# A fused attention and expert kernel: a new order of shared-bank users and score pairs in the first stage, and output gates worked out in the value part

## The chip, the core and the metric

The kernel runs on one core of one Trainium2 chip. The metric is the device time in microseconds of one launch, as the median of several runs. The core has TensorE (PE, with its weight loads shown as PEld), VectorE (DVE), ScalarE (ACT), GpSimd (POOL) and SyncE (SP, which here issues every DMA). PSUM has eight banks of 128 x 512 fp32.

## The reference, cut to what matters

For 16 batches of 112 tokens of width 256:

```
x = x + xcond(layernorm(x), ctx, ctx, tau, delta)   # 16 heads of 16, 375 context keys
x = x + ffn(layernorm(x))
# xcond: scores = q k^T * tau + delta, / sqrt(16); softmax; @ v; @ Wo + bo
# ffn: 8 heads, 8 experts per head
gate_v = get_sel(x, sel_v_w); gate_o = get_sel(x, sel_o_w)   # [b, s, head, expert]
v   = sum over experts of (x @ v_w[head, expert]) * gate_v
ctx = softmax(q k^T / sqrt(128)) @ v
out = sum over head, expert of (ctx * gate_o) @ o_w[head, expert]
# get_sel: sigmoid of logits, top 2 of 8 experts, divided by their sum, * route_scale
```

Both gates come from the same normed x. The output gates are not used before the last stage.

## The kernel before, in words

Four stages run one after the other; each engine has its own instruction list, and counting semaphores join them.

**The first stage** (cross_block, about 0 to 441 us of the span) handles one batch per step of 12 units, with batch b in its softmax, b + 1 in its maxima, b + 2 in its projections, b - 1 in its output. Every unit has one transposed score product (`scores_t`, L694). At the units listed in S_AT stands one of the eight score pairs of b + 1 (`scores`, L667): two matmuls into banks 0 and 1, which DVE reduces to row maxima (`maximum`, L536, a_nm). There is one set of these two banks, so each pair waits for the maximum before it. After pairs 3 and 7 DVE copies the maxima (L541, a_nmd), PE transposes them (`max_transpose`, L683), ACT and DVE make a high and a low part (L387; `max_low`, L476, a_mx), and SP sends them by two small DMAs into the stacked queries (L226, `maxima`). `scores_t` of units 0 to 5 wait for the first, those of 6 to 11 for the second. Bank 4 is shared by transposes of x, of the attention output (a_af), of the second norm (a_x) and of the maxima, and by the query projection; their waits on each other's readers fix their order.

**The value part** (attend_block, to about 790 us) has 14 blocks of 128 tokens with 16 units each. A unit is six matmuls of 512 columns (L1268) for four experts, into one of seven banks. ACT multiplies the first expert by its gate (L1001), DVE adds the other three (L1127, three a unit), in pairs of units; `halves_sum` (L1133) ends a block. The gates come in groups of up to four blocks: logits on PE (L1252) into bank 7, copies and an exponential on ACT, then 19 small DVE instructions (L1069 to L1098) with a wait after nearly each. They are cut in three pieces (`first_choice`, `second_choice`, `sum_chosen` with `set_gates`), placed after units n = 10, 12 and 14 of the block ahead. The logits of the output gates are copied aside (b_lgo).

**The pair part** (to about 985 us) handles two batches at a time: projections to queries and keys (L1285, copied by DVE L1149), scores (L1301), maxima (L1140, L1143), exponentials on ACT, reciprocal (L1155), a multiplication on POOL (L953), transposes (L1310), a copy (L1162) and the product with v (L1320). Output gates are worked out between these on DVE, transposed by PE (L1328, bank 4), copied by DVE (L1169) and stored. Beside it each of the first six pairs splits an expert weight (L957 on POOL).

**The output part** multiplies by the gates and by the expert weights; the change does not touch it.

Of the kernel before, what the change touches and what calls it, by code (L numbers as in the profile page):

```python
# [35 lines left out]
S_AT = (1, 2, 4, 5, 7, 8, 10, 11)  # L36
# [12 lines left out]
LG_AT = 9  # L49
# [55 lines left out]
def cross_block(nc, t, dr):  # L105
# [5 lines left out]
    with ExitStack() as ctx:  # L111
# [9 lines left out]
        for n in plain:  # L121
# [34 lines left out]
            "wk_in", "wq_in", "wv_in", "wo_in", "small_in", "w_hi", "w_lo", "d_q", "d_hi", "d_lo", "d_out", "tau", "consts", "keep", "zeros0", "zeros1", "zeros2", "v_ones", "fixed", "blank",  # L156
# [16 lines left out]
        def _(sp):  # L173
# [32 lines left out]
            def fixed_rows(b):  # L206

                sp.dma_start(kst[b][ROW_M:ROW_M + 4].bitcast(F32), spread(dscr[2:6, 0, :], 1, HALF)).then_inc(s["fixed"], 16)
                for half in range(2):
                    r = 64 * half + ROW_D  # L210
                    sp.dma_start(qst[b][r:r + 2, :, S * half:S * half + S].bitcast(F32), spread(dscr[2:4, 0, 0:S], 1, HALF)).then_inc(s["fixed"], 16)
# [144 lines left out]
        def _(act):  # L356
# [57 lines left out]
            def step(b):  # L414
                for u in range(UN):
                    if u == 0 and has(b - 2):
                        x2_high(b - 2)
                    if has(b):
                        softmax(b, u)
                    if u == 1 and has(b + 2):  # L420
                        k_high(b + 2, 0)
                        x_copy(b + 2)
# [4 lines left out]
                    if u == 4 and has(b):  # L427
                        max_high(b, 1)
# [20 lines left out]
        def _(dve):  # L449
# [93 lines left out]
            def step(b):  # L543
                for u in range(UN):
                    if u == 0 and has(b - 2):
# [3 lines left out]
                    if u == 1 and has(b + 2):  # L549
                        k_low(b + 2, 0)  # L550
# [4 lines left out]
                    if u == 4 and has(b):  # L555
                        max_low(b, 1)
# [38 lines left out]
        def _(pe):  # L595
# [16 lines left out]
            def x_transpose(b):  # L612
# [3 lines left out]
                if has(b - 2):  # L616
                    pe.wait_ge(s["m_lo"], 2 * (b - 2) + 1)
# [39 lines left out]
            def scores(b, g):  # L657
# [6 lines left out]
                if b < 3 and g == 0:  # L664
                    pe.wait_ge(s["fixed"], 48 * b + 48)
# [5 lines left out]
            def max_transpose(b, n):  # L671
                pe.wait_ge(s["mxd"], 2 * b + n + 1)
                if n and has(b + 2):
                    pe.wait_ge(s["qf"], 2 * (b + 2) + 2)
                elif n:
                    pe.wait_ge(s["x2_lo"], b - 1)
# [62 lines left out]
            def x2_transpose(b):  # L739
                pe.wait_ge(s["x2"], b + 1)  # L740
                pe.wait_ge(s["at"], b + 1)
                if has(b + 2):
                    pe.wait_ge(s["m_lo"], 2 * (b + 2) + 1)
                transposed(x2).then_inc(s["x2T"], 1)

            def step(b):
                for u in range(UN):
                    if has(b):
                        scores_t(b, u)
                    if u == 0 and has(b + 2):  # L750
# [13 lines left out]
                    if u == 3 and has(b):  # L764
                        max_transpose(b, 1)
# [13 lines left out]
                    if u == 11 and has(b - 1):  # L779
                        x2_transpose(b - 1)  # L780
# [5 lines left out]
def attend_block(nc, t, dr):  # L786

    with ExitStack() as ctx:
# [9 lines left out]
        lgo = sb("lgo", [128, NTB, H, E])  # L798
        x2a = [sb(f"x2a{i}", [128, 2, KD, 2, S], F32R) for i in range(2)]
        G = GB * H  # L800
# [853 lines left out]
```

## Time and profile before

| | us |
|---|---|
| median of 3 runs | 1324.24 (1319.38 to 1330.01) |
| profiled execution, device time | 1318.26 |
| its span | 1316.5 |
| first stage, 0 to 441 | 441 |
| between, to the first released bank | 27.6 |
| value part | 321.4 |
| pair part | 195 |
| output part | 331.5 |

Busy shares over the span are PE 86%, DVE 71%, ACT 35%, POOL 15%; the mean granted clock of TensorE is 0.945 of full speed. Since the stages have different limits, they are read one by one. In a row of the trace a bracket gives the engine's idle time just before the instruction and what ended it.

### The profile page before, as it was taken

To read this page: it belongs to the slowest core of one execution; us is meant where nothing else is said; L and a number is where in the kernel's file an instruction comes from. 1 tells how busy PE (TensorE), PEld (TensorE's weight loads), DVE (VectorE), ACT (ScalarE), POOL (GpSimd) and SP (SyncE) were. 2 spreads that over 40 slices of the span, in tenths; PEclk is the share of its full clock that TensorE was granted. 3 is DMA by queue.
4 is the path that set the end of the run, shared out by engine and by line. 5 is a ranking of instruction groups with operands and counts; after the bars stand their busy time and mean duration, and the time that the engine had idled before them with its cause. 6 is when DMAs were issued, how large, how long until landed. Compare 5 with 4: busy or idle time off the path is not lost. (4 is left out here: it accounts for less than half of the span.)

```text
span 1316.5 us, 21925 instructions
## 1 busy us (share of the span) xinstructions
PE 1133.0 (86%) x7682; PEld 971.0 (74%) x7682; DVE 938.6 (71%) x2020; ACT 457.9 (35%) x1124; POOL 194.8 (15%) x177
## 2 busy tenths in 40 slices
PE   3668877788776679999999998889959999999998
PEld 2566766676665467887887888888947888888887
DVE  4646666666663278778658666777748899898897
ACT  1233434434333132322222222434334344344443
POOL 4222232322312130000000001323212000000000
PEclk9778988988997789999999999999989999999999
DMA  6656675676651431100100004356538756656753
GB/s 122 118 94 107 141 115 104 133 120 130 114 95 33 151 106 49 45 28 25 48 25 18 31 17 132 110 160 180 161 91 277 230 194 228 219 200 219 239 200 104
DMA packets 169911, 161.63 MB, mean 123 GB/s; under 512 B 61132, under 2 KB 162208, under 8 KB 169824
## 3 DMA queue, kind: packets, MB, share of 16 engines
q1 hardware_dynamic: 169824, 160.50, 47.1%
q8 instruction: 52, 0.85, 0.3%
q14 instruction: 35, 0.29, 0.1%
HBM read 113.71 MB, written 22.53 MB: 103 GB/s over the span
## 5 line engine op out<-in xcount | busy, mean ns | idle before, releaser
L1529 PE MATMUL ps<-c_ow,c_wh 128*128 (+1 forms) x896 | 316.4, 398 | 14.2 <-DVE c_wl L1484 14.2
L1127 DVE SCALAR_TENSOR_TENSOR b_acc<-ps,b_gate,b_acc 128x128 f32<-128x128 f32 x672 | 189.3, 344 | 86.6 <-ACT b_acc L1001 85.4
L1530 PE MATMUL ps<-c_ow,c_wl 128*128 (+1 forms) x896 | 251.0, 280 | 0.0
L536 DVE TENSOR_REDUCE a_nm<-ps 112x2 f32<-112x750 f32 x128 | 119.8, 936 | 131.3 <-PE ps L667 129.3
L1529 PEld LDWEIGHTS ps<-c_ow,c_wh 128*128 128x128 f32 x896 | 169.0, 189 | 56.8 <-issue 12.9
L1268 PE MATMUL ps<-v_hi,b_x2r 128*128 128x512 f32 x560 | 184.4, 401 | 19.0 <-DVE b_acc L1127 11.6
L1468 ACT CAST c_wh<-ps 128x512 fp32r<-128x512 f32 x224 | 131.4, 588 | 190.4 <-DVE ps L1490 161.2
L412 ACT ACTIVATE a_pf<-ps 125x448 f32<-125x448 f32 x192 | 102.0, 540 | 213.5 <-PE ps L694 213.0
L1530 PEld LDWEIGHTS ps<-c_ow,c_wl 128*128 128x128 f32 x896 | 169.6, 189 | 0.0
L1490 DVE TENSOR_TENSOR ps<-c_cx,c_gb 128x512 f32<-128x512 f32 x224 | 153.1, 706 | 21.0 <-DMA c_gb<-gscr 14.1
L1484 DVE TENSOR_TENSOR c_wl<-ps,c_wh 128x512 fp32r<-128x512 f32 x224 | 153.9, 688 | 16.9 <-ACT c_wh L1468 8.1
L1001 ACT ACTIVATE b_acc<-ps,b_gate 128x128 f32<-128x128 f32 x224 | 80.2, 371 | 239.9 <-PE ps L1268 205.7
L1268 PEld LDWEIGHTS ps<-v_hi,b_x2r 128*128 128x128 f32 x560 | 106.8, 191 | 46.4 <-DVE b_acc L1127 13.3
L694 PE MATMUL ps<-a_qst,a_kst 128*125 128x224 f32 x384 | 86.9, 318 | 43.2 <-DMA a_qst<-a_mx 42.9
L1268 PE MATMUL ps<-v_lo,b_x2r 128*128 128x512 f32 x280 | 111.9, 400 | 0.0
L1268 PE MATMUL ps<-b_late_hi,b_x2r 128*128 128x512 f32 x336 | 110.2, 395 | 0.0
L694 PEld LDWEIGHTS ps<-a_qst,a_kst 128*125 128x125 f32 x384 | 65.1, 203 | 56.8 <-issue 49.3
L667 PE MATMUL ps<-a_kst,a_qst 114*112 114x376 f32 x256 | 71.7, 362 | 34.7 <-DVE a_nm L536 33.6
L953 POOL TENSOR_TENSOR b_att<-b_att,b_rden 112x896 f32<-112x896 f32 x16 | 27.1, 1697 | 435.9 <-DVE b_rden L1155 435.9
L1285 PE MATMUL ps<-b_x2a,b_qk_hi 128*128 128x224 f32 x512 | 89.3, 278 | 0.0
L1285 PE MATMUL ps<-b_x2a,b_qk_lo 128*128 128x224 f32 x256 | 73.7, 288 | 6.4 <-DVE b_qk L1149 6.3
L1285 PEld LDWEIGHTS ps<-b_x2a,b_qk_hi 128*128 128x128 f32 x512 | 79.1, 195 | 0.0
(154 smaller groups left out, 1748.8 us busy)
## 6 DMA issues: line engine op xcount, KB each, us to landing
c_gb<-gscr SPq DMA_DIRECT2D x56, 1024.0 KB, 5.1
a_kst<-a_kh SPq DMA_DIRECT2D x64, 188.0 KB
c_ow_full<-in_ow SPq DMA_DIRECT2D x8, 1024.0 KB, 7.6
vscr<-b_acc SPq DMA_DIRECT2D x14, 512.0 KB, 2.6
b_vb<-vscr SPq DMA_DIRECT2D x16, 448.0 KB, 4.7
cscr<-b_cs SPq DMA_DIRECT2D x32, 224.0 KB, 2.5
c_cx<-cscr SPq DMA_DIRECT2D x7, 1024.0 KB, 5.8
a_cst<-in_ctxT SPq DMA_DIRECT2D x16, 376.0 KB, 4.2
```

The lines of the kernel that those rows point to most:

```text
L412: a.activation(pf[n % RING][:], PS[0:KC, 2 + n % 2, 0:4 * S], ACT.Exp).then_inc(s["p"], 1)
L536: v.tensor_reduce(nm[:, n, :, g % QUAD], PS[0:S, 0:2, 0:SK], AX.X, ALU.max, negate=True).then_inc(s["mx"], 1)
L694: m = mm(PS[0:KC, 2 + n % 2, j * 2 * S:(j + 1) * 2 * S], kst[b % 3][:, i, KC * c:KC * c + KC], qst[b % 3][:, i], start=True, stop=True)
L1001: a.activation(acc[i % 2][:, half, h], PS[:, bank(i, n), 0:P], ACT.Copy, scale=gate[:, H * (i - V_GROUPS[group(i)][0]) + h, e:e + 1]).then ...
L1127: v.scalar_tensor_tensor(out=acc[i % 2][:, half, h], in0=PS[:, bank(i, n), k * P:(k + 1) * P], scalar=gate[:, H * (i - V_GROUPS[group(i)][ ...
L1268: m = mm(PS[:, bank(i, n)], x2r[:, i % X2_RING, l, k], expert_columns(r, k, h, half * 512), start=(c == 0), stop=(c == 5))
L1285: ins = mm(PS[:, m % 2, 2 * j * S:2 * (j + 1) * S], l[:, k, c], x2a[p % 2][:, r, k], start=(n == 0), stop=(n == 5))
L1468: a.copy(wh[q][:], w[q]).then_inc(s["w_hi"], 1)
L1484: v.tensor_tensor(wl[q][:], w[q], wh[q][:].bitcast(F32), ALU.subtract).then_inc(s["w_lo"], 1)
L1490: v.tensor_tensor(w[q], spread(cx[slot][:, h], 1, 2), gb[odd][:, 2 * q:2 * q + 2], ALU.mult).then_inc(s["w"], 1)
L1529: mm(PS[:, 4 + 2 * slot + i], wh[q][:, e, r], ow[:, he], start=(first and e == 0), stop=False, skip_group_check=True)
L1530: m = mm(PS[:, 4 + 2 * slot + i, 0:D], wl[q][:, e, r], ow[:, he, 0], start=False, stop=False, skip_group_check=True)
```

## The change

In the first stage the score pairs stand at units 1, 2, 3, 4, 6, 7, 8, 10 where they stood at 1, 2, 4, 5, 7, 8, 10, 11. The second transpose of the maxima moves from unit 3 to unit 0, that of the second norm from unit 11 to unit 0 of the next step, and the readers of bank 4 on ACT and DVE and the DMAs on SP move with them; `weighted` now stands ahead of `x_transpose`. Constant rows get a semaphore for each batch.

In the other part the output gates are worked out in blocks 2, 3, 7 and 11 of the value part, from a buffer of two groups, into a tile of their own (b_gate_o); PE transposes them in the block after, into bank 7, and ACT copies them. The value gates of groups 2 and 3 start after unit 2 of the block ahead, where they started after unit 10. The first logits stand ahead of the first unit, and the selection weights are loaded ahead of x. Nothing of the gates is left in the pair part. The second pair of x tiles is loaded later, since the transposed gates use its place.

```diff
-S_AT = (1, 2, 4, 5, 7, 8, 10, 11)
+S_AT = (1, 2, 3, 4, 6, 7, 8, 10)
-V_GROUPS = ((0, 2), (2, 6), (6, 10), (10, 14))
-O_GROUPS = ((0, 4), (4, 8), (8, 12), (12, 14))
+GROUPS = ((0, 2), (2, 6), (6, 10), (10, 14))
+V_TURN = (0, 1, 4, 6)
+O_TURN = (2, 3, 5, 7)
+O_BLOCK = (2, 3, 7, 11)
 # SP, first stage
+                if has(b):
+                    maxima(b, 1)
+                if has(b + 2):
+                    stack_k(b + 2, 0)
                 if has(b - 2):
                     store_x2(b - 2)
-                if has(b + 2):
-                    stack_k(b + 2, 0)
-                if has(b):
-                    maxima(b, 1)
 # PE, first stage
             def attention_transpose(b):
                 pe.wait_ge(s["af"], b + 1)
-                if has(b + 1):
-                    pe.wait_ge(s["m_lo"], 2 * (b + 1) + 2)
-                else:
+                if has(b + 3):
+                    pe.wait_ge(s["qf"], 2 * (b + 3) + 2)
+                elif b:
                     pe.wait_ge(s["x2_lo"], b)
...
                     if has(b):
                         scores_t(b, u)
+                    if u == 0 and has(b):
+                        max_transpose(b, 1)
                     if u == 0 and has(b + 2):
                         k_project(b + 2, 0)
+                    if u == 0 and has(b - 2):
+                        x2_transpose(b - 2)
                     if u in S_AT and has(b + 1):
                         scores(b + 1, S_AT.index(u))
+                    if u == 1 and has(b - 1):
+                        weighted(b - 1, 1)
                     if u == 1 and has(b + 2):
                         x_transpose(b + 2)
-                    if u == 1 and has(b - 1):
-                        weighted(b - 1, 1)
...
-                    if u == 3 and has(b):
-                        max_transpose(b, 1)
...
-                    if u == 11 and has(b - 1):
-                        x2_transpose(b - 1)
 # DVE, value part
                 if opens(i + 1) and i:
                     g = group(i + 1)
-                    if n == NU - 6:
-                        dve.wait_ge(s["ex"], g + 1)
-                        first_choice(v_size(g), v_logit(g))
+                    if n == logits_at(g) + 1:
+                        dve.wait_ge(s["ex"], V_TURN[g] + 1)
+                        first_choice(size(g), v_logit(g))
...
+                if i in O_BLOCK:
+                    g = O_BLOCK.index(i)
+                    if n == 2:
+                        dve.wait_ge(s["ex"], O_TURN[g] + 1)
+                        first_choice(size(g), o_logit(g))
+                    if n == 6:
+                        second_choice(size(g), o_logit(g))
+                    if n == 10:
+                        sum_chosen(size(g))
+                        if g:
+                            dve.wait_ge(s["gTp"], g)
+                        set_gates(size(g), gate_o, "gate_o")
 # DVE, pair part
-                if p and o_group(p - 1) is not None:
-                    gates_across(o_group(p - 1))
...
-                    if m == 3 and p in (1, 3, 5):
-                        second_choice(o_size(p // 2), o_logit(p // 2))
...
 # PE, value part
+            logits(0)
             for i, n in order:
                 unit(i, n)
-                if i == 0 and n == 2:
-                    logits(0)
-                if n == LG_AT and opens(i + 1):
+                if opens(i + 1) and i and n == logits_at(group(i + 1)):
                     logits(group(i + 1))
+                if i - 1 in O_BLOCK and n == 2:
+                    gate_transposes(O_BLOCK.index(i - 1))
...
-                if o_group(p) is not None:
-                    gate_transposes(o_group(p))
```

PE in the first stage, from the transposes of a_od in unit 3 to `scores_t` of unit 6, before:

```order
L719 MATMUL ps<-ident,a_od 112x128 [waits a_x1,a_od]
L683 MATMUL ps<-ident,a_nmd 16x112 [waits a_qf,a_mxd]
L694 MATMUL ps<-a_qst,a_kst 125x224 [waits a_p]
L667 MATMUL ps<-a_kst,a_qst 112x376 [waits a_mx]
L694 MATMUL ps<-a_qst,a_kst 125x224 [waits a_p]
L667 MATMUL ps<-a_kst,a_qst 112x376 [waits a_mx]
L609 MATMUL ps<-ident,a_af 128x112 [waits a_m_lo,a_af]
L694 MATMUL ps<-a_qst,a_kst 125x224 [waits a_m_in1,a_p]
```

and with the change:

```order
L719 MATMUL ps<-ident,a_od 112x128 [waits a_x1,a_od]
L694 MATMUL ps<-a_qst,a_kst 125x224 [waits a_p]
L669 MATMUL ps<-a_kst,a_qst 112x376 [waits a_mx]
L694 MATMUL ps<-a_qst,a_kst 125x224 [waits a_p]
L611 MATMUL ps<-ident,a_af 128x112 [waits a_qf,a_af]
L694 MATMUL ps<-a_qst,a_kst 125x224 [waits a_m_in1,a_p]
L669 MATMUL ps<-a_kst,a_qst 112x376 [waits a_mx]
```

The transpose of a_nmd is gone from here, and one score pair less stands between it and the transpose of a_af. The pair in unit 4 is pair 3, which a copy on DVE follows.

DVE at the same place with the change:

```order
L488 TENSOR_SCALAR a_qf<-ps,a_bq,a_tau 128x112
L538 TENSOR_REDUCE a_nm<-ps 112x2 [waits a_sc]
L543 COPY a_nmd<-a_nm 112x16 [waits a_mx,a_mT]
L509 RECIPROCAL a_rs<-ps 112x16 [waits a_aT,a_oT]
L511 TENSOR_TENSOR a_af<-ps,a_rs 112x256 [waits a_rs]
L471 SCALAR_TENSOR_TENSOR a_kl<-ps,a_bk,a_kh 128x376 [waits a_k_hi]
```

The maximum of pair 3 and its copy now stand ahead of the two instructions that make a_af; the maximum ahead of them before was that of pair 2, without a copy.

DVE in the value part, block 3, after its first two pairs of units, with the change (b_acc is the accumulated value):

```order
L1135 SCALAR_TENSOR_TENSOR b_acc<-ps,b_gate,b_acc 128x128 [waits b_acc] x4
L1084 TENSOR_SCALAR b_ex<-b_ex 128x256 [waits b_ex]
L1085 TENSOR_REDUCE b_gm<-b_lgo 128x32
L1086 TENSOR_TENSOR b_ea<-b_lgo,b_gm 128x256 [waits b_gs]
L1087 RECIPROCAL b_ex<-b_ex 128x256 [waits b_gs]
L1088 TENSOR_TENSOR b_eb<-b_ea,b_rank 128x256 [waits b_gs]
L1089 TENSOR_REDUCE b_gm<-b_eb 128x32 [waits b_gs]
L1090 TENSOR_TENSOR b_oh<-b_eb,b_gm 128x256 [waits b_gs]
L1175 TENSOR_TENSOR b_qk_lo<-b_qk_lo_full,b_qk_hi 128x1024 [waits b_qkw_hi,b_gs]
L1135 SCALAR_TENSOR_TENSOR b_acc<-ps,b_gate,b_acc 128x128 [waits b_v0] x2
```

Of these only L1175 (L1174 before) stood here; the seven rows on b_lgo came from the pair part.

## Rows read from the trace of the kernel before

**Rows 1.** Value part, pair part: busy us and count of each engine, clock, DMA share, GB/s.

```profile
468.60:790.00 321.40, 317.10 (x1398) 256.43 (x1398) 233.35 (x742) 87.82 (x235) 9.20 (x2) 0.99 0.10 33
790.00:985.00 195.00, 166.00 (x1398) 159.77 (x1398) 136.64 (x257) 73.02 (x298) 54.40 (x22) 0.95 0.50 140
```

**Rows 2.** PE, transpose of the second norm, two of 11: start, length, what, [idle before].

```profile
132.03 0.41 PE L609 MATMUL ps<-ident,a_x 112*128 112x112 f32 x2 [0.64 <-DVE a_x L527]
...
370.44 0.41 PE L609 MATMUL ps<-ident,a_x 112*128 112x112 f32 x2 [0.63 <-DVE a_x L527]
```

**Rows 3.** PE in one step of the first stage.

```profile
258.50 0.51 PE L667 MATMUL ps<-a_kst,a_qst 114*112 114x376 f32 x2
...
260.04 0.60 PE L667 MATMUL ps<-a_kst,a_qst 114*112 114x376 f32 x2 [0.82 <-DVE a_nm L536]
260.98 0.38 PE L609 MATMUL ps<-ident,a_af 112*128 112x112 f32 x2 [0.34 <-DVE a_mx L476]
263.45 0.46 PE L694 MATMUL ps<-a_qst,a_kst 128*125 128x224 f32 x2 [2.09 <-DMA a_qst<-a_mx]
...
272.00 0.60 PE L667 MATMUL ps<-a_kst,a_qst 114*112 114x376 f32 x2 [0.40 <-DVE a_nm L536]
...
273.63 0.60 PE L667 MATMUL ps<-a_kst,a_qst 114*112 114x376 f32 x2 [0.82 <-DVE a_nm L536]
274.87 0.41 PE L609 MATMUL ps<-ident,a_x 112*128 112x112 f32 x2 [0.64 <-DVE a_x L527]
275.10 0.45 PE L694 MATMUL ps<-a_qst,a_kst 128*125 128x224 f32 x2
```

**Rows 4.** DVE in the same step.

```profile
260.18 0.42 DVE L509 TENSOR_TENSOR a_af<-ps,a_rs 112x256 f32<-112x256 f32 x1
...
262.30 1.07 DVE L541 COPY a_nmd<-a_nm 112x16 f32<-112x16 f32 x1
...
272.19 0.31 DVE L476 SCALAR_TENSOR_TENSOR a_mx<-a_mr,a_keep_hi,ps 16x112 fp32r<-16x112 f32 x1
```

**Rows 5.** POOL in the same step.

```profile
261.81 1.53 POOL L316 TENSOR_TENSOR v_lo<-v_lo_full,v_hi 128x640 fp32r<-128x640 f32 x1
```

**Rows 6.** Part of that step, columns as in Rows 1.

```profile
263.00:268.00 5.00, 4.55 (x22) 4.26 (x22) 1.04 (x5) 0.78 (x2) 0.90 (x2) 0.66 0.98 127
```

**Rows 7.** PE at the start of the value part.

```profile
448.35 0.79 PE L1268 MATMUL ps<-v_hi,b_x2r 128*128 128x512 f32 x1 [7.40 <-DMA b_x2r<-x2scr]
...
454.12 0.22 PE L1252 MATMUL ps<-b_sel_hi,b_x2r 128*128 128x128 f32 x1
...
468.58 0.80 PE L1268 MATMUL ps<-v_hi,b_x2r 128*128 128x512 f32 x1 [7.36 <-DVE b_acc L1127]
```

**Rows 8.** DVE in the three pieces of a gate group: busy us, clock, DMA share, GB/s.

```profile
504.25:508.50 4.25, 4.05 (x8) 1.00 0.00 0
510.07:512.78 2.71, 2.53 (x7) 1.00 0.36 85
514.36:516.80 2.44, 2.27 (x8) 1.00 0.03 7
```

**Rows 9.** DVE in the value part, a steady pair of units.

```profile
480.67 1.75 DVE L1127 SCALAR_TENSOR_TENSOR b_acc<-ps,b_gate,b_acc 128x128 f32<-128x128 f32 x6 [1.05 <-ACT b_acc L1001]
```

**Rows 10.** PE behind that gate group.

```profile
519.30 0.50 PE L1268 MATMUL ps<-v_hi,b_x2r 128*128 128x512 f32 x1 [1.40 <-DVE b_acc L1127]
```

**Rows 11.** PE in the pair part.

```profile
865.68 3.40 PE L1301 MATMUL ps<-b_qk 128*112 128x112 f32 x32 [1.67 <-DVE b_qk L1149]
...
890.68 0.63 PE L1328 MATMUL ps<-ident,b_gate 128*64 128x128 f32 x4 [1.15 <-DVE b_gate L1098]
```

**Rows 12.** DVE at the start of that pair.

```profile
867.42 4.01 DVE L1143 TENSOR_SCALAR b_nms<-b_nm 112x4 f32<-112x4 f32 x1
```

**Rows 13.** POOL at the same time.

```profile
866.86 4.55 POOL L957 TENSOR_TENSOR c_ow<-c_ow_full,c_ow 128x2048 fp32r<-128x2048 f32 x1
```

**Rows 14.** PE ahead of the last pair.

```profile
960.95 0.64 PE L1328 MATMUL ps<-ident,b_gate 128*64 128x128 f32 x2 [4.38 <-DVE b_gate L1098]
```

More of the change, by code:

```diff
@@ L544, in step @@
                 for u in range(UN):
+                    if u == 0 and has(b):
+                        max_low(b, 1)
+                    if u == 0 and has(b + 2):
+                        k_low(b + 2, 0)
                     if u == 0 and has(b - 2):
@@ L672, in max_transpose @@
                 pe.wait_ge(s["mxd"], 2 * b + n + 1)
[L673 to L676, printed above, removed]
+                if n:
+                    pe.wait_ge(s["m_lo"], 2 * b + 1)
                 elif has(b - 2):
@@ L830, in group @@
         def group(i):
-            return next(g for g, (lo, hi) in enumerate(V_GROUPS) if lo <= i < hi)
+            return next(g for g, (lo, hi) in enumerate(GROUPS) if lo <= i < hi)
         def opens(i):
-            return i < NTB and V_GROUPS[group(i)][0] == i
+            return i < NTB and GROUPS[group(i)][0] == i
         order = [(i, n) for i, n0 in ((0, 0), (1, 0), (0, NU // 2), (1, NU // 2)) for n in range(n0, n0 + NU // 2)]
@@ L849, in projected, with size, logits_at @@
             return place[i, NU - 1] + 1
-        def o_group(p):
-            return {1: 0, 3: 1, 5: 2, 6: 3}.get(p)
+        def size(g):
+            return GROUPS[g][1] - GROUPS[g][0]
+        def logits_at(g):
+            return 9 if g == 1 else 1
         @block.sync
@@ L912, in _ @@
                     store_values(i - 1)
+                if i - 1 in O_BLOCK:
+                    store_gates(O_BLOCK.index(i - 1))
+            sp.wait_ge(s["gT_out"], 16 * len(GROUPS))
+            load_pair(1)
             store_values(NTB - 1)
@@ L990, in logits, with o_logits, gates_across @@
                 a.activation(ex[:, 0:H * n].rearrange("p (b h) e -> p b (h e)", b=n), both[:, :, 0], ACT.Exp, scale=-1.0).then_inc(s["ex"], 1)
-                a.copy(lgo[:, lo:hi].rearrange("p b h e -> p b (h e)"), both[:, :, 1]).then_inc(s["lg"], 1)
+                a.copy(lgo[:, g % 2, 0:H * n].rearrange("p (b h) e -> p b (h e)", b=n), both[:, :, 1]).then_inc(s["lg"], 1)
+            def o_logits(g):
+                act.wait_ge(s["lg"], 2 * max(g, 1) + 2)
+                if g == 1:
+                    act.wait_ge(s["gate_o"], 1)
+                else:
+                    act.wait_ge(s["gate"], max(g, 1) + 1)
+                a.activation(ex[:, 0:H * size(g)], lgo[:, g % 2, 0:H * size(g)], ACT.Exp, scale=-1.0).then_inc(s["ex"], 1)
+            def gates_across(g):
+                act.wait_ge(s["gTp"], g + 1)
+                if g:
+                    act.wait_ge(s["gT_out"], 16 * g)
+                a.copy(gT[:, 0:TB * size(g)], PS[0:H * E, 7, 0:TB * size(g)]).then_inc(s["gT"], 1)
             def first(i, n):
@@ L1034, in _ @@
                     late_high(2)
-                if n == LG_AT + 1 and opens(i + 1):
+                if opens(i + 1) and i and n == logits_at(group(i + 1)) + 1:
                     logits(group(i + 1))
+                if i in O_BLOCK and n == 1:
+                    o_logits(O_BLOCK.index(i))
+                if i - 1 in O_BLOCK and n == 4:
+                    gates_across(O_BLOCK.index(i - 1))
                 if n == 12 and 2 <= i < 2 + N_QKW:
@@ L1180, in _ @@
             dve.wait_ge(s["ex"], 1)
-            first_choice(v_size(0), v_logit(0))
-            second_choice(v_size(0), v_logit(0))
-            sum_chosen(v_size(0))
-            set_gates(v_size(0))
+            first_choice(size(0), v_logit(0))
+            second_choice(size(0), v_logit(0))
+            sum_chosen(size(0))
+            set_gates(size(0), gate, "gate")
             for i, n in order[::2]:
@@ L1294, in scores @@
                     pe.wait_ge(s["exp"], H * (b - 1))
-                p = (b - 3) // 2
-                if b % 2 and p >= 0 and o_group(p) is not None:
-                    pe.wait_ge(s["gT"], o_group(p) + 1)
                 for i in range(2):
@@ L1360, in _ @@
                 context(2 * p)
-                if o_group(p) is not None:
-                    gate_transposes(o_group(p))
             transposes(B - 1)
```

127 lines of the change are left out of this document (47 added, 80 removed).

## The prediction

> **What bounds the kernel now.** I read the busy time by stage first, then PE's rows in one stage after another, since PE is the engine that the ends of the first three stages follow. The output part has the same instructions before and after, so it is left as it is.
>
> The value part is PE's: 317.1 of 321.4 us busy at clock 0.99, with DVE at 233.4 [rows 1]. The pair part is PE's less clearly, 166.0 of 195 us. The reader should see there that the gaps of PE end on DVE [rows 11, 14]. The first stage is nobody's: its steps take (370.44 - 132.03) / 10 = 23.84 us on the mean [rows 2], and PE waits six times in each.
>
> **The first stage, part by part.** In the step shown the six waits are 0.82, 0.34, 2.09, 0.40, 0.82 and 0.64, together 5.11 us [rows 3]. Besides, TensorE stood at the lower of its levels (1.2 GHz, not 2.4) in most of a stretch of 5 us at mean clock 0.66, right after the 3.25 us of the first three waits within 4.2 us; 5 x 0.34 = 1.7 us went there [rows 6]. I cut the step in two at unit 7.
>
> *Second half, unit 7 to the next step's first product.* That product needs the first maxima sent by DMA. The low part ends at 272.19 + 0.31 = 272.50, and the product starts at 275.10, 2.60 us later [rows 3, 4]. In the order rows and the code DVE's list from the score pair of unit 7 to this low part keeps its members: a maximum, the values, the residual and statistics, a maximum, the last values, the low part. So this half keeps its length, about 7.7 us (estimate from the same step), although PE has less to do in it. The waits of 0.40, 0.82 and 0.64 are not saved: they turn into a wait for this DMA. This is the step of my reasoning on which most hangs.
>
> *First half.* The waits of 0.82, 0.34 and 2.09 go, since the second maxima are sent at the step's start and their 2.60 us lie beside the key projection: -3.25. Two pieces of PE work come in from the other half: the two transposes of the second norm, 275.10 - 274.87 = 0.23, and one score pair, at most 0.51 and by its spacing some 0.4. What is late next is the attention transpose. It waits for a_af on DVE, which now stands behind the maximum and the copy of pair 3 in unit 4. Between the issue of the pair ahead of a_af and its end the trace has 258.50 to 260.18 + 0.42 = 260.60, 2.10 us [rows 3, 4]. The copy adds 1.07 if it is held up as here, and nothing at the other end. So 2.1 to 3.2 us, of which PE fills 260.04 - 0.82 - 258.50 = 0.72 with work of its own: a new wait of 1.4 to 2.5. I take 2.1, a little over the middle, since the only row there is of this copy is the long one. A wait of 0.3 (estimate: the high and low parts, 0.23 and 0.31, and hand-overs, less the 1.0 of key projection) stands ahead of the second norm's transposes. Sum: -3.25 + 0.23 + 0.4 + 2.1 + 0.3 = -0.2 us a step, bounds -0.9 and +0.2.
>
> The clock: PE's idle time in the second half grows from 1.86 to about 3.0 us, nearly in one piece. A stretch like that, 3.25 in 4.2, was followed by the lower level; so I expect it at the start of each step instead of its middle, at the same 1.7 us. For 15 steps: **-3 us**. Bounds: +2.0 a step with a second slow stretch behind the wait of 2.1 (up to +30), and -1.5 a step where the slow stretch falls mostly on waiting (-23).
>
> The copy moves 112 x 16 elements, and its 1.07 us end with POOL's v_lo: 262.30 + 1.07 = 263.37 and 261.81 + 1.53 = 263.34 [rows 4, 5]. At its new place POOL has the three instructions ahead of v_lo, back to back. The Trainium skill, page SBUF — State Buffer, section SBUF: two separate sides, says that VectorE (in a two-port mode) and GpSimd hold a shared port pair for a whole instruction, and that the other is blocked. The rows agree with it for the copy. By it the copy is held up in every step.
>
> Worked out from the rows, a copy held up in every step makes the wait 2.5 in place of 2.1: 15 x (-0.2 + 0.4) = +3 us for the stage in place of -3.
>
> **The value part.** (a) Start. The logits began at 454.12 behind three units that began at 448.35, 5.77 us [rows 7]. Now they come first, but x arrives behind the selection weights (about 1.3 us, two issues) and at the lower level. I take 3.7 of 5.8 us. PE waits 7.36 us there for the first gates, so the whole of it counts: -3.7 (bounds -2 and -5). (b) Value gates of groups 2 and 3 had 9.40 us in three pieces two units apart [rows 8], and PE waited 1.40 behind each [rows 10]. With the first piece ten units earlier this goes: 2 x -1.4 = -2.8. (c) The output gates: 9.4 us for three groups and about 6 for the half-size one come to DVE. A steady pair of units leaves DVE 1.05 us [rows 9]. The group of rows 8 left DVE 9.4 - 2 x 1.05 = 7.3 us behind for a wait of 1.4, so PE's lead bears 4.8 (five banks of 1.4 less the pair's own time) to 5.9. In its three pieces four units apart an output group puts DVE behind by 4.25 - 1.05 = 3.2, then 3.2 - 1.05 + 2.71 - 1.05 = 3.8, then 3.8 - 1.05 + 2.44 - 1.05 = 4.1: hidden by the banks. Without that lead it would be 4 x 1.4 or more. Blocks 2 and 3 follow directly on group 1 of the value gates, and a weight split of 1.2 us stands there too; I put +1.2 for them. (d) Fourteen transposes move here, 0.5 us for four: +1.9. The ACT copies that replace DVE's lie in idle time of ACT, which is busy 87.8 of 321.4 us. Sum: -3.7 - 2.8 + 1.2 + 1.9 = **-3.4 us**, bounds -7 and +8.
>
> **The pair part.** What goes on PE: three waits of 1.67 us like the one at 865.68, where the copy of the last projection stood behind `first_choice`; three times 1.15 and 0.5 us of transposes as at 890.68, and a wait of 0.54 ahead of it; the last one, 4.38 and 0.5 [rows 11, 14]; and about 2.6 us of lower clock that followed those 4.38 us. Together 5.0 + 6.6 + 4.9 + 2.6 = 19. Against it stands POOL's weight split: 4.55 us from 866.86, and a DVE instruction of 112 x 4 elements beside it takes 4.01 us [rows 12, 13], which delays the exponentials and everything after. It comes from a load that SP issues in the pair before, and not from the gates, so it stays. In three of six pairs the overlap was only 2 to 3 us long. With shorter pairs it may be full in all, which takes back 3 x 3.2 = 9.6 (the difference of an odd and an even pair without their gates). Between -19 and -9.5, which are equally near, I take **-13 us**.
>
> **Sum.** -3 - 3.4 - 13 = -19.4, against the profiled execution's 1318.26: 1298.9. That execution lies under the three runs' median, 1324.24, at the low end of their spread; I add 4 and predict 1303 as the median.
>
> **Rivals.** *The slow stretch is absorbed* (0.17): it falls on the waits of both halves, -23 in the first stage. For it: nothing of the chain moved to unit 0 needs PE at once. Against it: the row after the 3.25 us shows dense matmuls at 0.66. Time 1283. *The pair part is paced by load, split and multiplication on POOL* (0.17): the 4 us collision in every pair, and ACT late behind the weight copy; gain of 5 there, 1312. *DVE sets the value part in blocks with gates* (0.10): if the lead bears less than 4.1 us, each of four output groups costs PE 2 to 3 us: +10, 1313. *The copy is held up by POOL in every step* (0.10): +6, 1309; for it the one long row, against it that POOL's instructions ahead of v_lo may be over by then. *Slower* (0.07): the wait ahead of the attention transpose brings a second slow stretch in each step of the first stage. The price is 1.7 plus the longer wait, 2 us a step, 30 in all; it outweighs the other stages' 16 us from 1.1 us a step on. Time 1333 to 1337. *The change does not do what it says* (0.04): a move of waits without effect, because the same DMA ends each step, and gates that were hidden anyway, 1320. The rest, 0.35, is my forecast, whose own range is 1294 to 1312.
>
> About 1% is what a measurement of this kernel can tell. Faster by over 1% is below 1311: nine tenths of the forecast, all of the first rival, most of the held-up copy, a third of the pair and value rivals: 0.66. Slower by over 1% is above 1337, with part of that rival and surprises: 0.06. Within 1%: 0.28. The range 1280 to 1322 leaves out the slow rival and the best tail of the first.
>
> **What would show it.** Right: steps of 23.4 to 23.9 us in the first stage; at a_af a PE wait near 2.1 and at the step's end one near 2.5 on the DMA of a_mx; value part near 318 us with waits of PE on b_acc under 2 us each; pairs of 20 to 23 us with no L1328-like wait. Wrong: steps under 22.5 or over 24.9, a wait of over 2 us behind each output group, or an L1143-like row that is still 4 us in every pair.

## The result, and the profile after

The changed kernel takes 1278.49 us in the median of 4 runs (1274.66 to 1281.89), the kernel before 1324.61 beside it. The ratio is 0.9643, 95% interval 0.9608 to 0.9678: 46 us less. I had predicted 1303 with a range of 1280 to 1322. The direction came as forecast; the gain is more than twice what I had summed up, and the time lies just below the range.

The stages of the two profiled executions, cut at the last transpose of the second norm, at the first released bank, at the first scores of the pair part and at the first product of the output part:

| | before | after | difference | predicted |
|---|---|---|---|---|
| first stage | 440.6 | 423.9 | -16.7 | -3 |
| to the first released bank | 28.0 | 24.8 | -3.3 | -3.7 |
| value part | 331.3 | 328.6 | -2.7 | +0.3 |
| pair part | 187.6 | 166.2 | -21.4 | -13 |
| output part | 329.0 | 331.7 | +2.8 | 0 |
| span | 1316.5 | 1275.2 | -41.3 | -19.4 |

The cut ahead of the pair part lies at 799.9 us of before, 10 us behind that of [rows 1]. The value part's +0.3 is the prediction's -3.4 without its start. The profile of before was one of its faster executions (1318.3 against medians of 1320 to 1325 in four comparisons), that of after an average one; so the medians are 46 us apart and the profiles 41.

From the page of after, first line; then three stretches with busy us and count of each engine, clock, DMA share and GB/s, which answer to [rows 1]:

```profile
PE 1120.0 (88%) x7682; PEld 964.8 (76%) x7682; DVE 919.8 (72%) x2016; ACT 458.4 (36%) x1128; POOL 194.3 (15%) x177
```

```profile
448.70:777.20 328.50, 325.44 (x1484) 263.94 (x1484) 265.15 (x826) 90.89 (x243) 9.22 (x2) 1.00 0.13 42
777.20:943.50 166.30, 147.87 (x1313) 144.97 (x1313) 97.20 (x173) 72.17 (x296) 54.21 (x22) 0.96 0.55 154
943.50:1275.20 331.70, 320.35 (x1792) 276.92 (x1792) 291.81 (x473) 133.59 (x224) 9.23 (x2) 0.99 0.64 209
```

DVE has 27 us more work in the value part and PE none of it to wait for: PE is busy 325.4 of 328.5 us. In the pair part PE waits or idles 18 us, where it was 30.

**The first stage.** PE at the products that wait for maxima sent by DMA, before (start, length, what, [idle before]):

```profile
54.65 0.76 PE L694 MATMUL ps<-a_qst,a_kst 128*125 128x224 f32 x2 [3.54 <-DMA a_qst<-a_mx]
70.61 0.73 PE L694 MATMUL ps<-a_qst,a_kst 128*125 128x224 f32 x2 [6.19 <-DMA a_qst<-a_mx]
82.26 0.45 PE L694 MATMUL ps<-a_qst,a_kst 128*125 128x224 f32 x2 [1.10 <-DMA a_qst<-a_mx]
```

and after:

```profile
53.75 0.76 PE L694 MATMUL ps<-a_qst,a_kst 128*125 128x224 f32 x2 [4.40 <-DMA a_qst<-a_mx]
74.38 0.45 PE L694 MATMUL ps<-a_qst,a_kst 128*125 128x224 f32 x2 [3.47 <-DMA a_qst<-a_mx]
96.51 0.45 PE L694 MATMUL ps<-a_qst,a_kst 128*125 128x224 f32 x2 [2.38 <-DMA a_qst<-a_mx]
```

Batch 0 took 82.26 - 54.65 = 27.6 us before and 74.38 - 53.75 = 20.6 after; its wait of 6.19 us in unit 6 is gone. There is no output of an earlier batch in this step, so the new wait at a_af does not stand in it either. This is no row of a steady step, and my sum, made from one step times 15, did not have it.

Why that wait was long: the SP row of before for these two small transfers, and two windows of before, one from the end of the low part to that product and one for the same thing in a later step [rows 3, 4].

```profile
64.03 1.37 SPq L226 DMA_DIRECT2D a_qst<-a_mx  x2
```

```profile
64.00:70.60 6.60, 0.42 (x2) 0.12 (x2) 3.03 (x7) 0.32 (x1) 2.91 (x5) 0.64 1.03 119
260.86:263.45 2.59, 0.38 (x2) 0.23 (x3) 2.49 (x4) 0.00 (x0) 2.40 (x4) 1.00 0.03 9
```

With the 16 DMA engines idle (share 0.03) the two transfers of 3.5 KB bring the product 2.6 us after the low part; with stacked keys just issued ahead (share 1.03) it is 6.6.

A step of after, PE and DVE at the attention transpose:

```profile
268.75 0.18 DVE L543 COPY a_nmd<-a_nm 112x16 f32<-112x16 f32 x1
268.86 0.26 DVE L509 RECIPROCAL a_rs<-ps 112x16 f32<-112x16 f32 x1
...
269.15 0.42 DVE L511 TENSOR_TENSOR a_af<-ps,a_rs 112x256 f32<-112x256 f32 x1
...
269.63 0.41 PE L611 MATMUL ps<-ident,a_af 112*128 112x112 f32 x2 [1.74 <-DVE a_af L511]
```

The new wait is there, at 1.74 us, and the copy is not held up (0.18 us). The copy behind pair 7 is held up instead, with POOL:

```profile
278.01 1.77 POOL L290 TENSOR_TENSOR a_cl<-a_cst,a_ch 128x752 fp32r<-128x752 f32 x1 [1.16 <-ACT a_ch L364]
278.80 1.00 DVE L543 COPY a_nmd<-a_nm 112x16 f32<-112x16 f32 x1
```

It took 0.17 to 0.18 us before. PE waits for a DMA there until 280.77, so it loses nothing by this.

The two halves of a step, cut at unit 7 as in the prediction (means over batches 2 to 13): before 16.15 + 7.74 us; in five executions with the new order 15.0 to 15.6 (mean 15.4) + 8.05 to 8.17 (mean 8.1). What makes the second half longer is SP, here in batch 12 of after, where unit 7 begins at 343.93 and the low part ends at 349.02:

```profile
348.85 0.60 SPq L221 DMA_DIRECT2D a_qst<-a_ql  x1
349.50 0.58 SPq L237 DMA_DIRECT2D x1scr<-a_xb  x1
350.12 1.36 SPq L227 DMA_DIRECT2D a_qst<-a_mx  x2
```

**The value part.** Before had the wait of 7.36 [rows 7] and three of 1.40, that of [rows 10] and

```profile
613.23 0.50 PE L1268 MATMUL ps<-v_hi,b_x2r 128*128 128x512 f32 x1 [1.40 <-DVE b_acc L1127]
707.17 0.50 PE L1268 MATMUL ps<-v_hi,b_x2r 128*128 128x512 f32 x1 [1.40 <-DVE b_acc L1127]
```

where after has

```profile
448.66 0.50 PE L1265 MATMUL ps<-v_hi,b_x2r 128*128 128x512 f32 x1 [1.16 <-DVE b_acc L1135]
497.80 0.50 PE L1265 MATMUL ps<-v_hi,b_x2r 128*128 128x512 f32 x1 [1.40 <-DVE b_acc L1135]
```

and the 6 us that follow the first of these, before and after, ran at different clocks:

```profile
468.60:474.60 6.00, 6.00 (x19) 4.82 (x20) 5.19 (x20) 3.56 (x7) 4.59 (x1) 0.71 0.71 217
```

```profile
448.66:454.66 6.00, 6.00 (x26) 4.87 (x27) 5.54 (x22) 4.66 (x9) 4.83 (x2) 1.00 0.99 345
```

Behind a wait of 7.36 us TensorE stood partly at its lower level (1.2 GHz), behind 1.16 us at the upper (2.4 GHz): 6 x 0.29 = 1.7 us.

**The pair part.** Its periods, from scores to scores, were 18.5, 25.5, 21.8, 25.5, 21.2, 24.2, 24.8 and 26.1 us; they are 16.6, 20.0, 21.4, 21.5, 22.9, 21.2, 19.0 and 23.6. Four of after:

```profile
813.91:835.28 21.37, 19.48 (x179) 19.10 (x177) 14.01 (x22) 9.17 (x38) 7.93 (x3) 1.00 0.59 158
835.28:856.82 21.54, 19.48 (x179) 19.11 (x178) 14.18 (x22) 8.69 (x37) 7.95 (x3) 1.00 0.55 155
856.82:879.76 22.94, 20.86 (x178) 20.65 (x177) 14.28 (x22) 10.30 (x38) 7.94 (x3) 0.93 0.53 147
900.93:919.93 19.00, 19.00 (x179) 19.00 (x177) 10.39 (x22) 9.55 (x38) 7.88 (x3) 1.00 0.36 106
```

The last has PE busy all the time; the others lose 2 us to a wait and one of them 1.4 more to a slow stretch behind it. The wait, with DVE and POOL:

```profile
815.11 4.56 POOL L961 TENSOR_TENSOR c_ow<-c_ow_full,c_ow 128x2048 fp32r<-128x2048 f32 x1 [1.62 <-ACT c_ow L96]
815.56 4.14 DVE L1151 TENSOR_SCALAR b_nms<-b_nm 112x4 f32<-112x4 f32 x1
822.49 0.37 PE L1282 MATMUL ps<-b_x2a,b_qk_lo 128*128 128x224 f32 x1 [1.81 <-DVE b_qk L1157]
```

It is the meeting of [rows 12, 13] again, now in five pairs: DVE's instruction of 112 x 4 elements ends at 819.70, POOL's split at 819.67.

### The profile page after: what moved, and what is told of

Read it like the earlier page. It is cut to its first block and busy times, and to the rows that moved or that the text cites. A ratio compares the mean times of both kernels' runs of the same rounds, so it can differ in the third digit from the quotient of the medians.

```text
span 1275.2 us, 21925 instructions
## 1 busy us (share of the span) xinstructions
PE 1120.0 (88%) x7682; PEld 964.8 (76%) x7682; DVE 919.8 (72%) x2016; ACT 458.4 (36%) x1128; POOL 194.3 (15%) x177
## 5 line engine op out<-in xcount | busy, mean ns | idle before, releaser
L1135 DVE SCALAR_TENSOR_TENSOR b_acc<-ps,b_gate,b_acc 128x128 f32<-128x128 f32 x672 | 184.6, 343 | 55.0 <-ACT b_acc L1020 54.1
L413 ACT ACTIVATE a_pf<-ps 125x448 f32<-125x448 f32 x192 | 102.3, 541 | 170.8 <-PE ps L694 170.3
L694 PE MATMUL ps<-a_qst,a_kst 128*125 128x224 f32 x384 | 90.8, 329 | 45.6 <-DMA a_qst<-a_mx 45.1
```

Source lines behind the costliest of these rows:

```text
L413: a.activation(pf[n % RING][:], PS[0:KC, 2 + n % 2, 0:4 * S], ACT.Exp).then_inc(s["p"], 1)
L694: m = mm(PS[0:KC, 2 + n % 2, j * 2 * S:(j + 1) * 2 * S], kst[b % 3][:, i, KC * c:KC * c + KC], qst[b % 3][:, i], start=True, stop=True)
L1135: v.scalar_tensor_tensor(out=acc[i % 2][:, half, h], in0=PS[:, bank(i, n), k * P:(k + 1) * P], scalar=gate[:, H * (i - GROUPS[group(i)][0] ...
```

## The experiments

Each was timed beside the kernel before, in three groups: the two halves and SP's two orders; the changed kernel once more and its single edits; and, on another chip, the three edits at once, the last version, the late split in the kernel before, and the kernel without the choice. Ratios are to the kernel before of the same group. Means of a stage are over the profiled executions whose code is the same in that stage.

**Each half alone.** The kernel before with the first stage's part alone, then with the gates' part alone (the functions of the one file put into the other, nothing else).

> The kernel before with the first stage's part of the change alone (score pairs, transposes, their readers, SP's order, a semaphore for each batch's constant rows); gates as before. Theory A (the traces): the first stage gains 16 to 17 us, of it about 10 in the first two steps, and the rest of the kernel nothing: 1324.6 - 16.5 = 1308, ratio 0.9875. Rival B (the prediction's account): the first stage gains 3 us, and the earlier start seen in the trace comes from the profiled execution alone: 1321, ratio 0.998.

> The kernel before with the gates' part of the change alone; first stage as before. Theory A (the traces add up by stage): start of the value part -3.3, value part -2.7, pair part -21.3, output part within 2: 27 to 29 us less, 1297, ratio 0.979. Rival B (the prediction's account): -16.4, 1308, ratio 0.988.

Measured: first stage alone 1313.07 us, ratio 0.9894 (0.9864 to 0.9925), 14 us less by the ratio; gates alone 1299.70, ratio 0.9813 (0.9778 to 0.9849), 25 us less. The product of the ratios is 0.9709; the whole change had 0.9643 and, repeated below, 0.9689 (0.9657 to 0.9722). So the parts add within their intervals, and both are larger than I had them (3 and 16). With the first stage's part alone the first two steps took 43.1 us (52.9 before, 42.8 after). Theory A holds in outline, yet the first trace of after flattered each: the first stage alone ended at 429.4 us, not 423.9, and in the gates-only execution the pair part took 176.7 us, not 166.2.

**SP's order, both ways.** First, into the kernel before:

```diff
                 if has(b - 2):
                     store_x2(b - 2)
-                if has(b + 2):
-                    stack_k(b + 2, 0)
                 if has(b):
                     maxima(b, 1)
+                if has(b + 2):
+                    stack_k(b + 2, 0)
```

> The kernel before with one edit: SP issues the second maxima of a batch ahead of the first half of the stacked keys. Theory A (the maxima's small transfer stands behind the key transfers in the first step, 5.2 us from its last issue to the product instead of about 1.2): the wait of 6.19 us at unit 6 of batch 0 falls to 2 to 3 us, 4 us gained there, and nothing in later steps, where the wait is 2.1 us anyway: -4 us. Rival B (the first step is bound by the key transfers themselves): the keys come later by as much, the wait moves to the next step: 0. Rival C (SP's queue is blocked by the early wait in each step): slower, +1 us a step, +15.

Measured: 1386.47 us, ratio 1.0455 (1.0414 to 1.0496): 61 us slower, four times what the worst theory had. The second maxima are ready only in the middle of a step, so SP, whose transfers come in the order of its list, issues the keys some 9 us later (235.33, where the step's other loads end at 224.95). All transfers of keys and queries then stand together, and the next small ones land behind them. Window, SP and PE of that kernel:

```profile
237.00:246.89 9.89, 8.66 (x88) 7.46 (x87) 5.42 (x14) 4.08 (x9) 2.10 (x3) 0.83 1.13 128
```

```profile
245.54 1.35 SPq L226 DMA_DIRECT2D a_qst<-a_mx  x2
```

```profile
251.09 0.73 PE L694 MATMUL ps<-a_qst,a_kst 128*125 128x224 f32 x2 [2.81 <-DMA a_qst<-a_mx]
```

From the end of the issue, 246.89, to the product it is 4.2 us, where an idle queue has 1.2 (260.86 + 1.36 = 262.22 to 263.45). In its steps of batches 2 to 13 this distance is 2.7 to 4.4 us, and a step takes 27.5 to 29.1. The wait of 6.19 in unit 6 of batch 0 became 2.1, as theory A had it, and that was worth nothing beside the rest. The Trainium skill, page DMA: Bandwidth & Descriptors, section Queues, rings and completion order, says that SP owns one ring on each of the 16 engines; that all its transfers share these agrees with the 4.2 against 1.2 us, though no run here had a second issuing engine.

Then SP's old order in the changed kernel (the same three calls, in the order store, keys, maxima).

> The changed kernel with SP's old order (store of the second norm, first keys, then the second maxima). Theory A (SP's order makes the gain of the first step): the maxima of batch 0 are issued behind the constant rows and the keys again, at about 62 instead of 55.6 us, and land near 67 where unit 6 asks at 62.5: +4 us in the first step, +0 to +1 in later ones, where unit 6 comes 9 us after the transpose: 1282 to 1284. Rival B (the transposes' new place makes it): no difference, 1278.

Measured: 1294.21, ratio 0.9773 (0.9728 to 0.9818), against 0.9643 and 0.9689 of the changed kernel: 6 to 17 us slower. But not where I said. Its batch 0 takes 22.7 us, with a wait of 2.37 in unit 6; five executions with the new order have 20.6 to 22.7 there, and three with the old one 26.8 to 27.6. So most of the gain of the first steps comes from the transpose's new place; SP's order may bear 1 us of it (22.7 against a mean of 21.4). From batch 2 to 15 its steps take 23.70 us on the mean, as in the slowest of five executions with the new order (23.14 to 23.71). Each of its steps from batch 3 to 14 begins with TensorE at the lower level; the waits are of the same length. Its pair part, whose code the edit does not touch, took 175.0 us. Whether SP's old order makes TensorE's lower level more frequent, and what its cost of 6 to 17 us is made of, stays open.

**The changed kernel once more.**

> The changed kernel once more, on the same chip as the three variants of it and as many runs of the kernel before, to see how much of its parts is constant. Theory A (same code, same time, but TensorE's lower level falls in some executions behind a wait and in others not): median 1274 to 1282, the pair part of the profiled execution anywhere from 166 to 177 us, the first stage's end within 6 us. Rival B (the 166 us of the first profile are the changed kernel's own, and the 175 to 177 of the two part versions come from their differences): 166 to 168 again.

Measured: 1277.63, ratio 0.9689; pair part 167.8, first stage 423.0. In seven executions profiled with the new pair part and its weight split as it was, that part took 166.2, 166.5, 167.1, 167.8, 172.9, 175.0 and 176.7 us. The code of this part is the same in all; two things differ. POOL's split (below) meets the scaling of the maxima in five pairs in the executions with 166.2, 166.5 and 167.1 us, and in six in the other four. And some waits are followed by a slow stretch, some are not. Two periods of the gates-only kernel beside the four of after above:

```profile
830.02:852.65 22.63, 20.87 (x178) 20.65 (x177) 13.97 (x22) 9.01 (x38) 7.95 (x3) 0.92 0.55 150
...
875.61:897.13 21.52, 19.48 (x178) 19.11 (x177) 14.17 (x22) 10.28 (x38) 7.95 (x3) 1.00 0.57 157
```

So theory A holds in its times, with the sixth meeting as a second cause, and one profile gives a stage of this kernel to some 5 us only. Means over executions: first stage 427.3 of five with the new order (423.0 to 431.3) against 439.6 of three with the old one (-12); pair part 170.3 of seven against 192.1 of three with the old code (187.6, 190.9 and 197.9; -22).

**POOL's split behind the maxima,** in the changed kernel and in the kernel before:

```diff
                 if p < O_EARLY:
+                    pool.wait_ge(s["nms"], 4 * p + 8)
                     o_low(p)
```

> The changed kernel, where POOL's weight split in each of the first six pairs also waits for the row maxima of the next pair. Theory A (the split and the DVE instruction of 112 x 4 elements hold each other up, which makes PE's waits on b_qk): those waits, 7.9 us in five pairs, go, and with them the slow stretches behind them; every scaling of the maxima takes 0.17 us; -8 to -14 us against the changed kernel. Rival B (the wait on b_qk is the exponentials' chain and not the split): same time. Rival C (the split, 4.6 us, now holds up POOL's next multiplication, which follows 5.3 us after its old end): +1 to +3 us a pair, up to +15.

> The kernel before, where POOL's weight split in each of the first six pairs also waits for the row maxima of the next pair. Theory A (three pairs of 25.5 us had the full meeting of split and scaling, with a wait of 1.7 us and a slow stretch of about 2 us behind it, the others half of one): pair part 187.6 less 8 to 12, 1311 to 1316. Rival B (beside the output gates' work DVE is late anyway, so that the meeting is hidden): 0 to -3, 1321.

Measured: in the changed kernel 1272.83, ratio 0.9621 (0.9590 to 0.9653) against 0.9689, with the pair part at 156.6 us; in the kernel before 1308.64, ratio 0.9894 (0.9868 to 0.9920), with the pair part at 178.5 instead of 187.6. In the changed kernel with that edit:

```profile
822.03 0.17 DVE L1152 TENSOR_SCALAR b_nms<-b_nm 112x4 f32<-112x4 f32 x1
...
824.64 4.58 POOL L961 TENSOR_TENSOR c_ow<-c_ow_full,c_ow 128x2048 fp32r<-128x2048 f32 x1 [4.67 <-DVE b_nms L1152]
```

```profile
820.39:839.39 19.00, 19.00 (x179) 19.00 (x178) 10.40 (x22) 9.22 (x38) 7.95 (x3) 1.00 0.66 179
839.39:858.38 18.99, 18.99 (x179) 18.99 (x177) 10.40 (x22) 8.65 (x37) 7.95 (x3) 1.00 0.66 177
```

The scaling takes 0.17 us in all 32 places, PE has no wait left in five pairs, and a pair takes its 19.0 us of products. Against the two profiles of the changed kernel that is 10 to 11 us less, and 9 less in the kernel before. By means the meeting cost 13 us in the changed kernel (170.3 of seven, 157.0 of three with this edit: 156.6, 155.4, 158.9) and 14 in the kernel before (192.1 of three, 178.5). Theory A's mechanism holds for both; in time the median of the first fell by 5 us, for 8 to 14, and the second came out at 1308.6 us, for 1311 to 1316. POOL's next multiplication, feared in theory C, starts right behind the split and holds up nothing. (Only 5 of the 10 us show in this median, within the interval of the two ratios; the profiled execution had a slower first stage, 431.3 us, from the same code.)

**The attention output ahead of the maximum of pair 3** on DVE:

```diff
+                    if u == 4 and has(b - 1):
+                        attended(b - 1)
                     if u in S_AT and has(b + 1):
                         maximum(b + 1, S_AT.index(u))
...
-                    if u == 4 and has(b - 1):
-                        attended(b - 1)
```

> The changed kernel, where DVE makes the attention output (a_rs, a_af) ahead of the maximum and copy of score pair 3. Theory A (the wait of 1.7 us ahead of the attention transpose is the maximum and copy in front of it): the wait goes or falls below 0.5 in each of 14 steps, the copy and the low part behind are not late, since their DMA is asked for in the next step: -1.2 us a step, -15 to -20. Rival B (the step's length is set by the maxima's DMA at its end, and the maximum that now comes 0.7 us later delays all score pairs after it): the time is waited at the step's end instead: -2 to +5.

Measured: 1269.07, ratio 0.9600 (0.9566 to 0.9634) against 0.9689; first stage 410.7 us. The wait at a_af is gone. The first stage is 12 to 13 us shorter than in the two profiles of the changed kernel, 17 shorter than the mean of five; the median fell by 9, less than theory A's 15 to 20.

**The first maxima two units earlier,** and then also between the halves of the queries on SP (the edits are shortened):

```diff
 # PE                                    # SP, second edit
-  u == 8: max_transpose(b + 1, 0)       -  stack_q(b + 2)
+  u == 6: max_transpose(b + 1, 0)       +  stack_q(b + 2, (0,))
 # ACT: max_high(b + 1, 0) at 7, not 9   +  maxima(b + 1, 0)
 # DVE: max_low(b + 1, 0) at 7, not 9    +  stack_q(b + 2, (1,))
 # SP: maxima(b + 1, 0) before store_x1
```

> The changed kernel, where the first maxima are transposed at unit 6 instead of 8, made at unit 7 instead of 9, and issued by SP ahead of the first norm's store. SP is busy with the query transfers until 276.3 in the step of the trace, so they can be issued 1.3 us earlier. Theory A (this chain ends each step): the wait at the step's start falls by 1.3 us, -15 to -20 us. Rival B (the two small transfers stand behind the query transfers just issued and land no earlier, as in the run with SP's maxima first): 0, or up to +10 where the low part now holds up the values on DVE.

> The changed kernel with three edits at once: POOL's weight splits in the pair part wait for the row maxima of the next pair, a_af is made ahead of the maximum and copy of pair 3, and the first maxima go through PE, ACT, DVE and SP two units earlier. Theory A (they take away three different waits): the gains add, 4.8 + 8.6 + 15.7 = 29 us less than the changed kernel's 1277.6, so 1249; with the pair part's full 10 us 1244. Rival B (the second and third work on one chain of the first stage, whose step the one or the other ends): the larger of the two counts, 1252 to 1257.

> The three edits at once, and SP issues the first maxima between the two halves of the query transfers, about 1.6 us earlier. Theory A (issue time sets the end of each step): the wait of 1.6 to 2.1 us at the step's start falls below 0.7, -1.2 us a step, -15 to -18 against the three edits alone. Rival B (the DMA engines are full of the query transfers, so that the small ones land hardly earlier, and the second half of the queries is late for the next score pair): 0 to +10.

Measured: earlier maxima alone 1261.92, ratio 0.9565 (0.9530 to 0.9600); all three edits 1242.11, ratio 0.9398 (0.9371 to 0.9425); with the transfer between the queries 1225.81, ratio 0.9274 (0.9246 to 0.9302). PE's waits from 60 to 440 us, in the order changed kernel, earlier maxima, three edits, and the last (line and releaser: us in total, times, longest):

```profile
PE ps L694 <- DMA a_qst<-a_mx: 40.7, 15, 3.5
PE ps L611 <- DVE a_af L511: 25.2, 15, 1.7
```

```profile
PE ps L694 <- DMA a_qst<-a_mx: 26.9, 14, 3.3
```

```profile
PE ps L694 <- DMA a_qst<-a_mx: 29.4, 14, 3.3
```

```profile
PE ps L696 <- DMA a_qst<-a_mx: 16.7, 14, 2.3
```

Counted from unit 7, the two transfers are issued at 5.4 us in the changed kernel, at 4.2 with the maxima earlier, alone or with the other edits, and at 2.2 in the last version (means over batches 2 to 13). The half step up to the product becomes 0.7 us shorter by the first 1.3 and 0.9 us shorter by the other 2.0, since the transfers then take longer from the end of the issue to the product: 1.3, 1.8 to 2.0, and 3.1 us. Whole steps are 1.1 and 1.3 us shorter. So the chain from the first maxima through DMA to the step's first product is what ends a step, but the half step gains only about half of what the issue is moved. The wait at the step's start fell to 0.8 to 1.6 us in the last version, not below 0.7 as theory A had it. The second edit brought 16 us, and the queries sent behind it were not missed. The three edits gave more than the sum I had written (1242 against 1249), so they add, as theory A had it. The last version beats both kernels, by 7.3% and about 4%.

**The output gates' price in the value part.** The 18 instructions of the choice were left out in blocks 2, 3, 7 and 11, so that the output gates of this kernel, and with them its result, are not those of the reference.

> The changed kernel without 18 of the 19 DVE instructions of each output gate group (the choice of experts and its sums); copies, exponential, transposes and stores of the gates stay, so this measures what DVE's part of the output gates costs in the value part, 9.4 us of DVE in each of three groups and about 6 in one. Theory A (the banks' lead bears it, as the traces show no PE wait behind them but one of 1.4): 0 to -1.5 us. Rival B (it has a price of 2 to 3 us a group): -6 to -10.

Measured: 1284.68, ratio 0.9700 (0.9656 to 0.9744), no different from 0.9689 and 0.9643; value part 328.0 us against 328.6 in both profiles of the changed kernel. Theory A: 0.6 us, for about 26 us less on DVE (239.1 against 265.2 busy).

## Why the prediction was right or wrong

**First stage, second half keeps its length: right in its mechanism, 0.4 us too short.** The wait for the first maxima's DMA was 2.1 to 3.4 us in the steps of after, where I had 2.5, and the experiments that moved this transfer moved the step's end with it. The low part ends 5.09 us after unit 7, as before. But SP is still busy with the queries and the store of the first norm in most steps: it issues the two transfers 5.1 to 6.2 us after unit 7, where before it was 5.1 to 5.3. I had read no row of SP.

**First half, new wait at a_af: right in place, 1.7 us for my 2.1.** The copy is not held up there by POOL; that rival falls. The half became 0.8 us shorter, where I had 0.2; with the 0.4 of the other half the step comes out near my sum, by two errors that cancel in part.

**Slow stretch moves to the step's start: mostly right.** Of the 14 steps of batches 2 to 15, ten begin with TensorE at the lower level for 2 us, one at the upper, three with both. A step takes 23.4 us on the mean of five executions (23.14 to 23.71) against 23.66 to 23.68 in three with the old order: -0.3, where I had -0.2.

**"For 15 steps: -3 us": here the step of the reasoning failed.** The first two steps are not like the others. They took 52.9 us before and 42.8 after; over executions the means are 52.3 of three and 43.9 of five, 8.4 less. With 13 steps of -0.26, -3.4, that makes the measured -12. Batch 0 gave 5.7 of it: the row of the cause, 6.19 us at 70.61, is a wait three times as long as the one of 2.09 at this place in the step that I had read (6.1 to 6.3 in all three executions, under 0.1 in the five). Batch 1 gave 2.7; its mean clock was 0.85 to 0.86 before and is 0.89 to 0.92 after, and no run separates what else is in it. I had read one steady step, and its waits, and multiplied. The bounds -23 and +30 held the value, the chosen term did not.

**Value part: with its start -6.0 for -3.4, from the terms named and one more.** (a) start -3.3 for -3.7. (b) the two waits of 1.40 gone: -2.8, as said. (c) the output gates' work +0.6 for +1.2, and the transposes with what is left +1.2 for +1.9 (this is the rest of the sum; no run has them alone). Not in my sum: 1.7 us of lower clock behind the wait of 7.36 us. In the gates-only execution that stretch stayed (clock 0.72 behind a wait of 2.06) and the value part took 330.1, which is 331.3 - 2.8 + 1.8. The rival in which DVE sets this part falls.

**Pair part: the term that was mis-sized, -13 for a mean of -22.** The 19 us of waits, transposes and clock at the end were about right: without the meeting of split and scaling in either kernel the part takes 178.5 against a mean of 157.0 us, -21.5. The 6 us that I gave back for the weight split were not: the meeting costs 14 us before and 13 after, so that nothing is given back. DVE's held-up instructions were 4.01, 2.62, 4.01, 2.09, 3.19 and 2.09 us long before, 18.0 together, and are 2.44, 4.14, 4.31, 4.30 and 3.94 after, 19.1; in the sixth pair of this execution the split comes too late to meet any. What it cost in the kernel before I had read as belonging to the gates in half of the pairs, and the "difference of an odd and an even pair" was mostly a slow stretch behind the wait, which I did not cost: PE was busy 22.2 us in those pairs at clock 0.93, and is 19.5 at 1.00. My own list of what to look for had the L1143-like row of 4 us in every pair down as a sign of being wrong; it is there in four pairs, and costs what it cost before.

**The median.** I added 4 us to the profiled sum. The profile of before lay 7 us under the median of 17 runs, that of after 1.5 under its own: about right, and worth 2 us of the miss. The sum of the means, -12 - 6 - 22 = -40, stands against 43 and 46 us measured in two comparisons (1320.5 to 1277.6, 1324.6 to 1278.5); I cannot place the rest of 3 to 6 us, and single profiles scatter by as much.

**DVE beside POOL.** The copy of pair 3 is over in 0.18 us. That of pair 7 takes 1.00 us and ends at 279.80, POOL's instruction beside it at 279.78; the scaling of 0.17 us takes 4.14 and ends within 0.03 us of POOL's split, and some 10 us came back when the two were kept apart. The trace agrees with the Trainium skill, page SBUF — State Buffer, section SBUF: two separate sides, by which VectorE in a two-port mode and GpSimd share one port pair, and whichever starts first holds it for its whole instruction. I had weighed it for the copy of pair 3, where it did not decide.

## What to carry to other kernels

Read the first and last turns of a pipelined loop by themselves: one row may hold more than all steady turns. Where two engines hold each other up, order them by a wait on what is short, and look for the small transfer that ends each turn: issue it ahead of large ones that are not needed as soon, but not so early in the list that the wait for its data holds those back. And before a stage's time is explained from a single profile, see how far a second one of the same code is from it.

## What the runs showed of the hardware

- The same wait of about 2 us of PE was followed by TensorE's lower level in some periods and not in others, with the same code (21.5 against 22.6 us). With five meetings of split and scaling the pair part took 166 to 167 us in three executions, with six 168 to 177 in four.
- The reader of two 3.5 KB transfers starts 1.2 us after the end of their issue with idle DMA engines, and 2.7 to 5.2 us after it behind transfers of 188 and 56 KB on the same queue.
- A DVE instruction of 0.17 us took up to 4.5 us beside a POOL instruction of 4.56 us, and 0.17 us in all 32 places once POOL waited for it.
- One wait moved up in SP's list cost 61 us, more than the whole change had brought.
